# Twelve functions of a three-stage attention kernel with two waits exchanged

### What is the reference?

```python
x = x + _layernorm(gated_linear_attention(_layernorm(x)))   # chunks of 64 tokens, 4 heads
x = x + _layernorm(ffn_stack(_layernorm(x)))                # the stack below
# ffn_stack, for each of 2 layers:
h = shift_token(x)
q, k, v = split(h @ wqkv, 3)                 # 8 heads of 64
q, k = rotary_xpos(l2norm(q) * qs, l2norm(k) * ksc)
x = x + local_attention(q, k, v) @ wo        # windows of 64, own and previous one
h = layernorm(shift_token(x)) * lg + lb
a, g = split(h @ w1 + b1, 2)
x = x + (a * gelu(g)) @ w2 + b2
```

### What does the change do?

In twelve functions one wait is moved to the head of the waits of its instruction (in one of them, `scores_beside_states`, two places and several waits). No semaphore, count or instruction is added or removed. The functions are on all four compute engines; eight of them belong to the recurrent block and run 8 times, four to the attention of the layers and run 32 times.

```diff
             def decay_log(t, par):
+                wait(pool, s["ksoft_ready"], t + 1)
                 wait(pool, s["gmin_ready"], t + 1)
-                wait(pool, s["ksoft_ready"], t + 1)
                 wait(pool, s["cum_ready"], t)
...
                 def scale_qk(n, par):
+                    wait(pool, s["inv_ready"], N + 1)
                     wait(pool, s["add_ready"], N + 1)
-                    wait(pool, s["inv_ready"], N + 1)
...
             def scores_beside_states(t, par):
+                wait(pe, s["kd_ready"], t + 1)
+                wait(pe, s["u1_ready"], t)
                 wait(pe, s["qg_ready"], t + 1)
-                wait(pe, s["kd_ready"], t + 1)
                 wait(pe, s["atm_ready"], t)
-                wait(pe, s["u1_ready"], t)
...
                 for i in range(2):
+                    wait(pe, s["half_done"], t - 1 + i)
                     wait(pe, s["at_done"], 2 * t + i)
-                    wait(pe, s["half_done"], t - 1 + i)
...
             def transpose_kd(t, par):
+                wait(pe, s["at_done"], 2 * t + 2)
                 wait(pe, s["kd_ready"], t + 1)
-                wait(pe, s["at_done"], 2 * t + 2)
                 wait(pe, s["kdtok_ready"], t)
...
             def transpose_o(t, par):
+                wait(pe, s["gin_ready"], issued["vg"])
                 wait(pe, s["og2_ready"], t + 1)
                 wait(pe, s["v_ready"], issued["vg"])
-                wait(pe, s["gin_ready"], issued["vg"])
...
                 def project_qk(n, par):
+                    wait(pe, s["sq_ready"], N)
                     wait(pe, s["ht_ready"], N + 1)
-                    wait(pe, s["sq_ready"], N)
                     wait(pe, s["rot_ready"], N)
...
                 def scores(n, par):
+                    wait(pe, s["pt_ready"], N)
                     wait(pe, s["qkt_ready"], N + 1)
-                    wait(pe, s["pt_ready"], N)
...
             def copy_kd(t, par):
+                wait(act, s["atm_ready"], t + 1)
                 wait(act, s["kdt_done"], t + 1)
-                wait(act, s["atm_ready"], t + 1)
                 wait(act, s["kv_done"], t - 1)
...
                 def copy_probs_t(n, par):
+                    wait(act, s["pt_done"], N + 1)
                     wait(act, s["pv_done"], N)
-                    wait(act, s["pt_done"], N + 1)
...
             def decay_min(t, par):
+                wait(dve, s["kabs_ready"], t + 1)
                 wait(dve, s["gk_done"], t + 1)
-                wait(dve, s["kabs_ready"], t + 1)
                 wait(dve, s["logsig_ready"], t)
...
             def gate_input(t, par):
+                wait(dve, s["v_ready"], t + 1)
                 wait(dve, s["vg_done"], t + 1)
-                wait(dve, s["v_ready"], t + 1)
                 wait(dve, s["gate_ready"], t - 1)
```

### Where does the old version spend its time?

How to read it: one execution, slowest core, us unless ns; L and a number is a source line. 1 busy time by engine, 2 the same in 40 slices (tenths; PEclk the granted TensorE clock), 3 DMA queues, 4 the chain that set the end, 5 groups by cost and what they waited for, 6 DMA issues and landing times. The chain is left out here.

```text
span 421.6 us, 14510 instructions
## 1 busy us (share of the span) xinstructions
PE 396.5 (94%) x5363; PEld 269.9 (64%) x5363; DVE 336.6 (80%) x717; ACT 302.8 (72%) x658; POOL 289.7 (69%) x284
## 2 busy tenths in 40 slices
PE   4979998999999999999999999999999999999994
PEld 2656665556766767676666566666767767665563
DVE  4777887899799999899654377898999899864666
ACT  3767877778688878878864247688788878875424
POOL 2586888998888788877715346677777777761425
PEclk9998999999999999999999999999999999999999
DMA  7840000000000000000000000000000000000012
GB/s 192 306 111 3 2 5 2 3 2 2 11 12 9 15 9 8 12 13 9 8 9 14 0 2 2 9 9 8 15 9 8 15 10 8 14 6 14 7 37 64
DMA packets 21059, 10.45 MB, mean 25 GB/s; under 512 B 13252, under 2 KB 20224, under 8 KB 20992
## 3 DMA queue, kind: packets, MB, share of 16 engines
q1 hardware_dynamic: 20384, 9.32, 8.1%
q10 hardware_dynamic: 608, 0.21, 0.2%
HBM read 6.38 MB, written 1.05 MB: 18 GB/s over the span
## 5 line engine op out<-in xcount | busy, mean ns | idle before, releaser
L679 PE MATMUL psum<-wqkv_sb,h_t 128*128 128x512 f32 x192 | 93.4, 597 | 0.1
L476 POOL TENSOR_TENSOR qr<-rot 128x1024 f32<-128x1024 f32 x32 | 75.8, 2370 | 21.0 <-DVE rot L2131 16.7
L485 POOL TENSOR_TENSOR qr<-qr,inv 128x1024 f32<-128x1024 f32 x32 | 60.9, 1903 | 28.0 <-ACT inv L1481 28.0
L2139 DVE TENSOR_REDUCE ss<-sq 128x16 f32<-128x1024 f32 x32 | 38.9, 1216 | 14.1 <-ACT sq L1470 14.1
L2159 DVE TENSOR_REDUCE neg_max<-psum 128x4 f32<-128x512 f32 x64 | 41.2, 685 | 5.0 <-PE psum L679 4.0
L679 PE MATMUL psum<-z_t,w_sb 128*128 128x512 f32 (+1 forms) x96 | 44.7, 595 | 0.0
L1497 ACT ACTIVATE probs<-probs 128x512 f32<-128x512 f32 x62 | 38.0, 631 | 7.3 <-DVE probs L2166 6.4
L679 PEld LDWEIGHTS psum<-wqkv_sb,h_t 128*128 128x128 f32 x192 | 31.6, 191 | 17.4 <-issue 17.0
L2131 DVE TENSOR_TENSOR rot<-psum,cos_t 128x1024 f32<-128x1024 f32 x32 | 39.1, 1222 | 2.9 <-PE psum L679 1.9
L1441 ACT ACTIVATE gelu<-psum,columns 128x512 f32<-128x512 f32 (+1 forms) x24 | 16.5, 686 | 34.4 <-PE psum L679 34.4
L2166 DVE TENSOR_TENSOR probs<-psum,neg_max 128x512 f32<-128x512 f32 x62 | 39.7, 680 | 0.2
(11 more groups left out here) (157 smaller groups left out, 929.0 us busy)
## 6 DMA issues: line engine op xcount, KB each, us to landing
wqkv_sb<-in_L_ffn_wqkv SPq DMA_DIRECT2D x1, 1536.0 KB, 10.0
hcat<-middle SPq DMA_DIRECT2D x32, 32.0 KB
hcat<-middle SPq DMA_DIRECT2D x32, 31.8 KB
out_x<-pong SPq DMA_DIRECT2D x7, 128.0 KB, 1.8
x_in<-in_L_attn_x SPq DMA_DIRECT2D x2, 384.0 KB, 4.6
w_sb<-in_L_ffn_w SPq DMA_DIRECT2D x1, 682.0 KB
cos_base<-rotary_cos SPq DMA_DIRECT2D x1, 512.0 KB, 5.2
sin_base<-rotary_sin SPq DMA_DIRECT2D x1, 512.0 KB, 7.0
```

The source lines that it names most:

```text
L476: pool.tensor_tensor(o, a, b[:, :, ::-1, :], ALU.add).then_inc(s["add_ready"], 1)
L485: pool.tensor_tensor(a, a, inv[:, :].unsqueeze(2).to_broadcast([P, 2 * AH, DH]), ALU.mult).then_inc(s["qr_ready"], 1)
L679: return pe.matmul(o, w, m, start=start, stop=stop, skip_group_check=skip)
L2139: dve.tensor_reduce(ss[:, 0:4 * AH:2], sq[:, :].rearrange("p (h e) -> p h e", e=DH), AX.X, ALU.add).then_inc(s["ss_ready"], 1)
```

### How long did it take before?

| What | us |
|---|---|
| time, median of 3 runs (421.07 to 421.37) | 421.1 |
| span of the profiled execution | 421.6 |
| PE (TensorE) busy | 396.5 |
| DVE (VectorE) busy | 336.6 |
| ACT (ScalarE) busy | 302.8 |
| POOL (GpSimd) busy | 289.7 |
| PE busy, in the 90.00 us from 25 to 115 (recurrent block and first tiles) | 82.25 |
| PE busy, in the 75.00 us from 115 to 190 (attention, first layer) | 74.99 |

### What did the forecast say?

The prediction took the attention (some 270 us) to be bound by TensorE and a ring through every engine. Gains of 0.7 us there and 0.3 us elsewhere made 421.1 - 1.0 = 420.1 us, between 418.5 and 421.6.

### Faster or slower?

Run time went down by 0.51%.

The kernel took 419.4 us (median of 4 runs, 418.68 to 419.65) against 421.18 us before; the ratio is 0.9949, with a 95% interval of 0.9935 to 0.9963, so about 2.1 us less (0.0051 x 421.18). The ratio is not the quotient of the two medians, which are 1.8 us apart (0.9958, inside the interval).

The account below looks back on a forecast made before the run.

Parts of the forecast that it names:

- How the waits are placed: On POOL, from `rotate_add` and `scale_qk`: the first-written wait sits in the instruction, the others in an instruction ahead of it.
- The release of the scaling of `qr` gets shorter by 0.05 us: In `scale_qk` on POOL: writing `inv_ready` first takes a step out of the path, about 0.05 us a tile.
- Half of it counts, 0.7 us: In the attention: transposes wait for `qr` 29 times, 1.45 us at most; half taken, as TensorE has little hole to close.
- 0.3 us from the recurrent block and from `copy_probs_t`: Further gain of 0.3 us there; the block's eight functions run 8 times each, TensorE busy 82.25 of 90 us.

Follow-up runs that it names:

- run 8: Not a follow-up run: part of "run 8 times", said of the functions of the recurrent block; no kernel or time belongs to it.

### Why was the prediction right in its direction and wrong about the place?

The main cause of the 2.1 us is the recurrent block, in which the late waits now sit in the instruction itself. With its seven functions changed alone the kernel took 419.61 us against 421.64, a ratio of 0.9950, and the whole change has 0.9949. More than half of it is one function of TensorE, `scores_beside_states`: alone it brought 0.30% (1.3 us), and the other six functions 0.22% (0.9 us; 0.6 us by the medians).

- **How the waits are placed: right.** The forecast read from two neighbours on POOL that the wait written first is held by the instruction, and that the rest go into semaphore instructions ahead of it. The traces bear it out on all engines. The Trainium skill, page "Perfetto Trace Analysis", section "Identifying Dependency Chains", says that an instruction that waits for several engines may have EventSemaphore instructions put in before it for the additional conditions; the trace agrees, with four of them before the first load of `scores_beside_states`.
- **The release of the scaling of `qr` gets shorter by 0.05 us: right**, 0.14 to 0.07 us after `inv`.
- **Half of it counts, 0.7 us: wrong, and this step failed.** With the four functions of the attention changed alone the kernel took 421.51 us, a ratio of 0.9994 with 1 inside its interval, and from the first scaling to the last it was 287.1 us against 287.2. The forecast saw that the projection ahead of the transposes reaches past their first load, and took half all the same. That the transposes wait for `qr` 29 times does not make `qr` their limit: the load comes 521 ns after the start of TensorE's matmul ahead of it, mostly the last of the projection, with the four functions changed as without. The wait from the end of the scaling to that load grew from 345 to 411 ns, by just what was gained.
- **0.3 us from the recurrent block and from `copy_probs_t`: mis-sized.** The recurrent block alone brought 2.1 us, and the four functions of the attention, `copy_probs_t` among them, nothing that can be seen. The forecast gave no sum for the 0.3 us. Its one reason, that TensorE is busy for 82.25 of 90 us there, still left 7.75 us of idle time, and its one price of a release, 0.05 us, was POOL's. It did not look at TensorE, where a semaphore instruction costs more and the function with nine waits had two more behind the late one: with that function changed alone, its start came 0.2 us sooner after the state `u` in the five steps in which `u` holds it up, and its second half 0.09 us sooner after the first in all seven steps.
- **The two errors partly cancelled.** The total of 1.0 us was a sum of 0.7 that was not there and 0.3 that was seven times as large; that it came out on the right side, and the time within the range, owes as much to luck as to the mechanism of the waits.

The trace of before had more to mislead: it held a stretch of 3.4 us at half of TensorE's clock (30.4 to 33.8 us) that a repeat of the same kernel did not have. The attention's first scaling of `qr` started 4.0 us earlier in the trace of after than in that of before, but only 2.0 us earlier than in the repeat.

### What carries over to other kernels?

Where an instruction has several waits, write first the one that comes last: it is then held by the instruction, and the others are checked while the engine still waits. It pays in a chain that passes through many short instructions of several engines (here 2.1 us in a block of some 65 us), and most for instructions with many waits, because the semaphore instructions behind the late one are added to it; where an engine with queued work sets the start anyway, as the projection did here, it pays nothing. Before a difference of two traces is explained, run the old kernel once more: here half of the difference was the execution's.

### What did the runs show of the hardware?

The price of a wait outside its instruction differs by engine. From the semaphore's update in the trace to the start of the instruction (for PE, of its first matmul), where the engine stood waiting, the medians in the unchanged kernel's repeat were, with the late wait in the instruction and in a semaphore instruction of its own ahead:

```
ACT     23 ns and  83 ns
DVE     23 ns and  93 ns
PE      45 ns and 136 ns
POOL    73 ns and 133 ns   (175 ns behind a semaphore instruction with two waits)
```

The second figures rest on few cases for ACT and DVE (9 and 4). Further semaphore instructions of PE behind the late one add to it: with one more it was 242 ns, with two 302 ns (the first half of `scores_beside_states`); with that function changed and none behind, 90 to 126 ns. The compiler also pairs the waits from the outside in, as the records of the nine waits of `scores_beside_states` show before and after the change: after the first, which the instruction holds, the second and the last as written share the semaphore instruction nearest to it, and the middle ones stand farthest ahead.
